# Leaving out empty half tiles of a routed expert's second product on one Trainium2 core

## The chip, the cores and the metric

The kernel runs on 1 core of one Trainium2 chip, alone. The metric is the device time of one execution in microseconds (us), the median of several runs. Engines are named as in the profile: PE is TensorE's matmuls and PEld its weight loads (the two overlap), DVE is VectorE, ACT is ScalarE, POOL is GpSimd, SP is SyncE. A q behind an engine's name (PEldq) stands for its instruction sequencer: register arithmetic, branches and loads of a register from memory.

## What is computed

The reference is one transformer block with adaptive layer norm over x of [2, 2048, 256]: a sliding-window attention (16 heads, window 128), and then a feed-forward part with one shared expert and eight routed ones. The routed part is what the change touches:

```python
logits = xf @ Wg                      # xf: 4096 tokens x 256
idx = jnp.argmax(logits, axis=-1)     # one expert of 8 for each token
final = jnp.zeros_like(xf)
for e in range(8):
    y = geglu(xf, W1[e], W2[e], W3[e])      # gelu(x @ w1) * (x @ w2) @ w3
    final = final + jnp.where((idx == e)[:, None], y, 0.0)
return shared + final
```

W1 and W2 are [256, 1024] per expert and W3 is [1024, 256]. With the inputs that the reference draws, the experts 0 to 7 get 515, 482, 487, 467, 570, 536, 486 and 553 tokens. In tiles of 256 tokens that is 3, 2, 2, 2, 3, 3, 2 and 3 tiles, 20 in all; in halves of 128 tokens it is 5, 4, 4, 4, 5, 5, 4 and 5, 36 in all. So 4 of the 40 halves hold no token: the second half of the third tile of the experts 0, 4, 5 and 7. In order of work these are the tiles 3, 12, 15 and 20.

## The kernel before

There are four stages, which overlap at their seams: projections, attention, the shared expert in 16 tiles of 256 tokens, and the routed experts in 20 tiles. All products are of 32-bit numbers split into a high and a low part, so each product is three matmuls (low by high, high by low, high by high). Each engine has one instruction stream, written out by hand with semaphores between the engines.

While the shared expert's first tiles run, DVE and PE work out the routing. `choose` finds each token's expert, `rank` (PE) counts the tokens ahead of each, and `find_bounds` (DVE, lines 939 to 958) turns the counts per expert, which `rank` leaves in `rows_ps[:, D:D+E]`, into `bounds`: the number of the first tile of each expert, with one more at the end. It is a chain of small instructions, each waiting for the one before (`order.step`). `find_slots`, `mark_high`, `mark_parts` and `mark_low` follow in later steps of the same program, in between the DVE work that each piece of the shared expert needs (`product`, `low_product`, `add_shared`).

In the routed stage (`experts`, line 1328 on) each of PE, ACT, DVE and POOL runs `tiles`: for each expert it loads `first` and `end` from `bounds` into registers, runs `body` for the first tile, and then a loop of `body` for the others. Expert 0 to 5 are in a hardware loop of two experts a turn, 6 and 7 are written out. The body for one tile of 256 tokens (two parts of 128, `SUB` = 2; `KF` = 8 pieces of the inner dimension) is:

- PE: for j of 0 to 7 the gate and up products (12 matmuls each, `products`, lines 502 to 504), into a ring of four PSUM buffers; then 4 transposes of the next tile's rows (L1514); then the second product ("down", lines 1536 to 1538): for k of 0 to 7 it waits for `a_ready` of piece k and does 3 matmuls for each of the two parts c, so 48 in all. Part c goes to its own PSUM bank `y_ps[:, c]`.
- ACT: for each j gelu (L1446), then the high part of the piece before (L1441). DVE: for each j the product of gelu and up (L1475), then the low part of the piece before (L1469), which raises `a_ready`. In the first tile of every expert but the last, ACT and DVE also split an eighth of the next expert's weights for each j (L1454 and L1482). The last low part comes behind the last such split.
- DVE behind that: the low part of the next tile's rows (L1464, raises `h_ready`, for which PE's next tile waits), the gates (L1496), and when PE has raised `y_done` the gated result (L1502, raises `y_used`) and the sum (L1505).
- POOL: gathers rows by indirect DMA, scatters results, and loads weights.

Of the kernel before, what the change touches and what calls it, by code (L numbers as in the profile page):

```python
# [24 lines left out]
I32 = mybir.dt.int32  # L25
U32 = mybir.dt.uint32
ALU = mybir.AluOpType
ACT = mybir.ActivationFunctionType
AX = mybir.AxisListType
ds = bass.ds  # L30

P = 128
B, S, D = 2, 2048, 256
# [4 lines left out]
KF = F // P  # L38
E = 8
CHUNKS = T // P  # L40
TILE = 256
SUB = TILE // P
# [16 lines left out]
HALVES = SUB * (TILES_MAX + 1)  # L59
# [472 lines left out]
def attend(nc, g, dram, t, p_sems):  # L532
# [285 lines left out]
    def vector(dve):  # L818
# [120 lines left out]
        def find_bounds():  # L939
# [16 lines left out]
            order.step(nc.vector.tensor_scalar(bounds[:, 1:], tile_sums[:, at, E0:], 1.0, None, ALU.add))  # L956
            order.step(nc.vector.tensor_scalar(g.starts[:], bounds[:, 0:E], -1.0, float(TILE), ALU.add, ALU.mult))
            nc.vector.tensor_copy(g.bounds[:], bounds[:]).then_inc(s["bounds_ready"], 1)

# [348 lines left out]
def weights(g, slot, which, k, cols, n):  # L1308

    at = which * KD * F + k * n  # L1310
    cols = slice(at + cols.start, at + cols.stop)
    return g.w_hi[slot][:, cols], g.w_lo[slot][:, cols]
# [14 lines left out]
def experts(nc, g, dram, s_shared):  # L1327
# [12 lines left out]
    def tiles(eng, body, before=None):  # L1340

        def expert(e, slot, more):
            first = eng.value_load(g.bounds[0:1, ds(e, 1)], min_val=1, max_val=TILES_MAX)
            end = eng.value_load(g.bounds[0:1, ds(e + 1, 1)], min_val=2, max_val=1 + TILES_MAX)
            if before:
                before(e)
            body(first, slot, e + 1 if more else None)
            with eng.If(end > first + 1):  # L1350
                with eng.Fori(first + 1, end) as i:
                    body(i, slot, None)

        with eng.Fori(0, E // 2 - 1) as k:
            for u in range(2):
                expert(2 * k + u, (u + 1) % 2, True)
        for e in (E - 2, E - 1):
            expert(e, (e + 1) % 2, e < E - 1)
# [6 lines left out]
    def pool(pool):  # L1365
# [22 lines left out]
        pool.wait_ge(s["nothing_yet"], 2)  # L1388
        pool.wait_ge(s_shared["bounds_ready"], 1)
        pool.wait_ge(g.ids_ready, 1)  # L1390
# [6 lines left out]

        def body(i, slot, nxt):
            at, after = pool.snap(pool.to_reg(i * SUB - SUB)), pool.snap(pool.to_reg(i * SUB))
# [33 lines left out]
    def scalar(act):  # L1433
# [3 lines left out]

        def body(i, slot, nxt):
            def high(j):
# [21 lines left out]
    def vector(dve):  # L1461
# [3 lines left out]

        def body(i, slot, nxt):
            def low(j):
# [41 lines left out]
    def tensor(pe):  # L1509
# [7 lines left out]

        def body(i, slot, nxt):
            for j in range(KF):
# [9 lines left out]
            pe.wait_ge(s["y_used"], i)  # L1529
            for k in range(KF):  # L1530
                pe.wait_ge(s["a_ready"], KF * i + k + 1 + 4)
                w_hi, w_lo = weights(g, slot, 2, k, slice(0, D), D)
                for c in range(SUB):
                    cols = slice(c * P, (c + 1) * P)
                    out = y_ps[:, c, 0:D]
                    nc.tensor.matmul(out, a_lo[:, k, cols], w_hi, start=(k == 0), stop=False)  # L1536
                    nc.tensor.matmul(out, a_hi[:, k, cols], w_lo, start=False, stop=False)  # L1537
                    ins = nc.tensor.matmul(out, a_hi[:, k, cols], w_hi, start=False, stop=(k == KF - 1))  # L1538
            ins.then_inc(s["y_done"], 1)

        pe.wait_ge(s_shared["mul_done"], KF * STEPS)
        pe.wait_ge(s_shared["lo_split"], len(SPLIT_AT) + len(SPLIT_NEXT))
        tiles(pe, body, lambda e: pe.wait_ge(s["lo_split"], e + 1))

# [3 lines left out]
class Globals:  # L1548


    def for_all(self, t):
# [15 lines left out]
        self.held_all = t.sb("held_all", [P, E], BF16)  # L1567
        self.bounds = t.sb("bounds", [P, E + 1], I32)
        self.ahead = t.sb("ahead", [P, P], BF16)
        self.ones = t.sb("ones", [P, P], BF16)  # L1570
# [212 lines left out]
```

## Time and profile before

| | us |
|---|---|
| median of 3 runs | 1122.12 |
| lowest and highest run | 1121.47, 1124.99 |
| the profiled execution | 1123.68 |
| its span in the profile | 1122.1 |
| PE busy | 1043.3 (93%) |
| PEld busy | 968.5 (86%) |
| DVE busy | 793.4 (71%) |
| ACT busy | 618.7 (55%) |
| POOL busy | 515.9 (46%) |

The times in the views are those of one profiled execution, counted from the start of its span; 1.6 us of its 1123.68 lie outside of the span. A matmul record lasts about 0.28 us, but the next one starts 0.118 us later: they are pipelined, so what a matmul costs is the distance of two starts, and an idle time of PE in a view is counted from the modelled end of the one before and is 0.16 us shorter than the hole in the row of starts. Idle time of an engine other than the one that sets the pace costs nothing. The routed stage is the part from about 757 us to the end. The view of one line's instructions also shows the sequencer's work that no other view shows.

### The profile page before, as it was taken

The page shows a single profiled execution, that of the slowest core. Times are in us where ns is not written, and L with a number is a line of the kernel's source. Part 1 is how long each engine was busy: PE and PEld are TensorE (multiplying, and loading weights), DVE is VectorE, ACT ScalarE, POOL GpSimd, SP SyncE. Part 2 cuts the span into 40 slices and gives each one's busy share as a digit, 9 for nine tenths or more (in the row PEclk, how much of TensorE's full clock was granted, in tenths as well). Part 3 has the DMA queues.
Part 4 walks back from the last instruction along what each step waited for, and adds up shares of the span by engine and source line. Part 5 has one row for each costly group of instructions (what it writes and reads, how often), then busy time and mean ns, then how long its engine had stood idle before and what let it go on. Part 6 is the DMA issues. An engine that isn't in the chain of part 4 may idle for free.

```text
span 1122.1 us, 29889 instructions
## 1 busy us (share of the span) xinstructions
PE 1043.3 (93%) x10749; PEld 968.5 (86%) x10750; DVE 793.4 (71%) x1802; ACT 618.7 (55%) x1617; POOL 515.9 (46%) x982
## 2 busy tenths in 40 slices
PE   4989799999999997898999999999999999999995
PEld 4887577777777776888999999999999999999995
DVE  5997799999999998457654444447577766657553
ACT  3665688888888887422433333335365544535332
POOL 5664267777777776300010000023556566555442
PEclk9999899999999998899999999999999999999998
DMA  5998744554755440040140101014143244141110
GB/s 163 314 314 301 208 130 132 149 145 130 237 153 143 135 132 16 11 145 20 39 142 30 34 24 39 29 39 145 53 151 114 91 159 159 47 159 44 48 44 28
DMA packets 130016, 128.93 MB, mean 115 GB/s; under 512 B 9456, under 2 KB 119024, under 8 KB 129904
## 3 DMA queue, kind: packets, MB, share of 16 engines
q1 hardware_dynamic: 118240, 89.17, 26.2%
q0 software_dynamic: 11664, 38.28, 10.0%
q8 instruction: 69, 1.13, 0.4%
q14 instruction: 43, 0.35, 0.1%
HBM read 89.66 MB, written 37.75 MB: 114 GB/s over the span
## 4 chain that ended last, share of the span: by engine, by line
PE 53%; DVE 1%; issue 0%; POOL 0%; ACT 0%; POOLq 0%; DVEq 0%; ACTq 0%
PE s_ps L502 11%; PE s_ps L504 11%; PE s_ps L503 11%; PE pt_ps L1537 3%; PE pt_ps L1536 3%; PE pt_ps L1538 3%; PE pt_ps L1211 2%; PE pt_ps L1213 2%; PE pt_ps L1212 2%; PE o_ps L1514 1%; PE o_ps L1251 1%; POOL out_dram L1379 0%; DVE high_is L980 0%; DVE chunk_at L986 0%; DVE gated_y L901 0%
## 5 line engine op out<-in xcount | busy, mean ns | idle before, releaser
L502 PE MATMUL s_ps<-s_h_hi,w_lo 128*128 128x256 f32 x1152 | 325.8, 283 | 1.3 <-issue 1.1
L503 PE MATMUL s_ps<-s_h_lo,w_hi 128*128 128x256 f32 x1152 | 323.5, 281 | 0.0
L504 PE MATMUL s_ps<-s_h_hi,w_hi 128*128 128x256 f32 x1152 | 323.0, 280 | 0.0
L502 PEld LDWEIGHTS s_ps<-s_h_hi,w_lo 128*128 128x128 f32 x1152 | 217.2, 189 | 2.0 <-issue 1.9
L503 PEld LDWEIGHTS s_ps<-s_h_lo,w_hi 128*128 128x128 f32 x1152 | 217.8, 189 | 0.1
L504 PEld LDWEIGHTS s_ps<-s_h_hi,w_hi 128*128 128x128 f32 x1152 | 217.8, 189 | 0.0
L131 POOL TENSOR_TENSOR scrap<-scrap 128x1 f32<-128x1 f32 x130 | 38.9, 306 | 318.9 <-PE o_ps L1251 176.9
L675 POOL TENSOR_SCALAR_AFFINE_SELECT pt_prev<-pt 128x1024 f16<-128x1024 f16 x128 | 139.7, 1091 | 83.3 <-DVE pt L834 56.4
L1446 ACT ACTIVATE gelu<-s_ps 128x256 f32<-128x256 f32 x160 | 61.2, 382 | 177.6 <-PE s_ps L504 176.5
L786 ACT ACTIVATE gelu<-s_ps 128x256 f32<-128x256 f32 x128 | 49.2, 384 | 195.5 <-PE s_ps L504 195.5
L894 DVE TENSOR_TENSOR a<-gelu,s_ps 128x256 f32<-128x256 f32 x128 | 53.8, 421 | 141.9 <-ACT gelu L786 140.6
L733 ACT ACTIVATE probs<-s_ps,neg_max 128x128 f32<-128x128 f32 x512 | 146.5, 380 | 13.9 <-DVE neg_max L829 11.9
L1475 DVE TENSOR_TENSOR a<-gelu,s_ps 128x256 f32<-128x256 f32 x160 | 66.9, 418 | 78.5 <-ACT gelu L1446 78.5
L1147 PE MATMUL o_ps<-v_win,pt 128*128 128x49 bf16 x512 | 82.7, 185 | 27.5 <-DVE inverse_sums L843 26.7
L824 DVE COPY_PREDICATED s_ps<-pick,s_ps 128x512 f32<-128x512 uint32 x128 | 87.2, 682 | 9.2 <-PE s_ps L1101 9.2
L829 DVE TENSOR_REDUCE neg_max<-s_ps 128x4 f32<-128x512 f32 x128 | 88.4, 691 | 4.4
L1536 PE MATMUL pt_ps<-w_hi,a_lo 128*128 128x256 f32 x320 | 91.5, 286 | 0.0
L1147 PEld LDWEIGHTS o_ps<-v_win,pt 128*128 128x128 f16 x512 | 52.1, 102 | 45.3 <-issue 39.6
L1537 PE MATMUL pt_ps<-w_lo,a_hi 128*128 128x256 f32 x320 | 89.9, 281 | 0.0
L1538 PE MATMUL pt_ps<-w_hi,a_hi 128*128 128x256 f32 x320 | 89.9, 281 | 0.0
L1116 PE MATMUL pt_ps<-ident,probs 128*128 128x128 f32 x512 | 83.5, 286 | 2.7 <-DVE pt L834 2.7
L1148 PE MATMUL o_ps<-v_win,pt 128*128 128x49 bf16 x512 | 82.6, 185 | 0.0
(243 smaller groups left out, 3215.9 us busy)
## 6 DMA issues: line engine op xcount, KB each, us to landing
w_raw_next<-in_W POOLq DMA_DIRECT2D x21, 1024.0 KB, 7.2
qk_scratch<-qk_hilo SPq DMA_DIRECT2D x16, 1024.0 KB, 4.3
q_stack<-qk_scratch SPq DMA_DIRECT2D x128, 128.0 KB, 3.0
k_stack<-qk_scratch SPq DMA_DIRECT2D x128, 128.0 KB, 3.1
v_scratch<-v_rows SPq DMA_DIRECT2D x16, 400.0 KB, 2.6
v_win<-v_scratch SPq DMA_DIRECT2D x32, 200.0 KB, 3.5
x_res<-in_x SPq DMA_DIRECT2D x16, 256.0 KB, 2.8
h_rows_scratch<-h SPq DMA_DIRECT2D x32, 128.0 KB, 3.0
```

Of the source, the lines that this page charges most:

```text
L502: nc.tensor.matmul(out, l_lo, r_hi, start=(i == 0), stop=False)
L503: nc.tensor.matmul(out, l_hi, r_lo, start=False, stop=False)
L504: last = nc.tensor.matmul(out, l_hi, r_hi, start=False, stop=(i == n - 1))
L675: nc.gpsimd.affine_select(out=pt_prev[:, slot].rearrange("p s h t -> p (s h) t"), in_=pt[:, slot].rearrange("p s h t -> p (s h) t"), compa ...
L733: ins = nc.scalar.activation(probs[:, slot, i], own[:, i], ACT.Exp, bias=neg_max[:, slot, i:i + 1])
L824: nc.vector.copy_predicated(own, pick, prev).then_inc(s["joined_ready"], 1)
L829: nc.vector.tensor_reduce(neg_max[:, n % RING, :], quad(n)[0], AX.X, ALU.max, negate=True).then_inc(s["max_ready"], 1)
L1116: ins = nc.tensor.transpose(pt_ps[:, n % 2, i * P:(i + 1) * P], probs[:, n % RING, i], g.ident[:])
L1147: nc.tensor.matmul(out, pt[:, slot, 1, i], own, start=True, stop=False)
L1536: nc.tensor.matmul(out, a_lo[:, k, cols], w_hi, start=(k == 0), stop=False)
L1537: nc.tensor.matmul(out, a_hi[:, k, cols], w_lo, start=False, stop=False)
L1538: ins = nc.tensor.matmul(out, a_hi[:, k, cols], w_hi, start=False, stop=(k == KF - 1))
```

## The change

It has two parts. `find_bounds` gets seven more DVE instructions, which work out for each expert a limit: twice its first tile's number, plus its count of halves, less 2. It is kept in a new small tensor `limits`. And the routed body of PE computes the down product half by half: first all eight pieces of c = 1, if the tile's second half is below the limit, and then all eight pieces of c = 0. PE loads the limit into a register at the start of each expert, behind `first` and `end`. The other engines' code is as before but for an unused argument; POOL waits for `bounds_ready` of 2 instead of 1.

```diff
@@ find_bounds (DVE)
             order.step(nc.vector.tensor_scalar(g.starts[:], bounds[:, 0:E], -1.0, float(TILE), ALU.add, ALU.mult))
+            order.step(nc.vector.tensor_scalar(tiles[:], rows_ps[:, D:D + E], float(P - 1), None, ALU.add))
+            order.step(nc.vector.tensor_copy(whole[:], tiles[:]))
+            order.step(nc.vector.tensor_scalar(whole[:], whole[:], P.bit_length() - 1, None,
+                                               ALU.logical_shift_right))
+            order.step(nc.vector.tensor_copy(tiles[:], whole[:]))
+            order.step(nc.vector.tensor_scalar(tiles[:], tiles[:], 1.0, -float(SUB), ALU.max, ALU.add))
+            order.step(nc.vector.scalar_tensor_tensor(tiles[:], bounds[:, 0:E], float(SUB), tiles[:],
+                                                      ALU.mult, ALU.add))
+            nc.vector.tensor_copy(g.limits[:], tiles[:]).then_inc(s["bounds_ready"], 1)
             nc.vector.tensor_copy(g.bounds[:], bounds[:]).then_inc(s["bounds_ready"], 1)
@@ tiles (each engine)
-            if before:
-                before(e)
-            body(first, slot, e + 1 if more else None)
+            limit = before(e) if before else None
+            body(first, slot, e + 1 if more else None, limit)
@@ body (PE)
             pe.wait_ge(s["y_used"], i)
-            for k in range(KF):
-                pe.wait_ge(s["a_ready"], KF * i + k + 1 + 4)
-                w_hi, w_lo = weights(g, slot, 2, k, slice(0, D), D)
-                for c in range(SUB):
-                    cols = slice(c * P, (c + 1) * P)
-                    out = y_ps[:, c, 0:D]
+
+            def down(c, done):
+                cols = slice(c * P, (c + 1) * P)
+                out = y_ps[:, c, 0:D]
+                for k in range(KF):
+                    pe.wait_ge(s["a_ready"], KF * i + k + 1 + 4)
+                    w_hi, w_lo = weights(g, slot, 2, k, slice(0, D), D)
                     nc.tensor.matmul(out, a_lo[:, k, cols], w_hi, start=(k == 0), stop=False)
                     nc.tensor.matmul(out, a_hi[:, k, cols], w_lo, start=False, stop=False)
                     ins = nc.tensor.matmul(out, a_hi[:, k, cols], w_hi, start=False, stop=(k == KF - 1))
-            ins.then_inc(s["y_done"], 1)
+                if done:
+                    ins.then_inc(s["y_done"], 1)
+
+            for c in range(SUB - 1, 0, -1):
+                with pe.If(limit > i * SUB - SUB + c):
+                    down(c, False)
+            down(0, True)
@@ tensor
-        tiles(pe, body, lambda e: pe.wait_ge(s["lo_split"], e + 1))
+        def before(e):
+            limit = pe.value_load(g.limits[0:1, ds(e, 1)], min_val=1, max_val=HALVES)
+            pe.wait_ge(s["lo_split"], e + 1)
+            return limit
+        tiles(pe, body, before)
```

PE's instructions at the start of the down product of a routed tile, before the change:

```order
L1514 MATMUL o_ps<-ident,rows 128x128 x3
L1536 MATMUL pt_ps<-w_hi,a_lo 128x256 [waits e_a_ready,e_y_used]
L1537 MATMUL pt_ps<-w_lo,a_hi 128x256
L1538 MATMUL pt_ps<-w_hi,a_hi 128x256
L1536 MATMUL pt_ps<-w_hi,a_lo 128x256
L1537 MATMUL pt_ps<-w_lo,a_hi 128x256
L1538 MATMUL pt_ps<-w_hi,a_hi 128x256
L1536 MATMUL pt_ps<-w_hi,a_lo 128x256 [waits e_a_ready]
```

The same place with the change:

```order
L1522 MATMUL o_ps<-ident,rows 128x128 x3
L1552 ISA [waits e_y_used]
L1552 COMPARE_AND_BRANCH
L1545 MATMUL pt_ps<-w_hi,a_lo 128x256 [waits e_a_ready]
L1546 MATMUL pt_ps<-w_lo,a_hi 128x256
L1547 MATMUL pt_ps<-w_hi,a_hi 128x256
L1545 MATMUL pt_ps<-w_hi,a_lo 128x256 [waits e_a_ready]
```

Three matmuls now stand between the waits for two pieces where six stood, and a register operation and a branch stand ahead of the first.

PE's sequencer at the start of an expert, before the change (`bounds` is loaded for `first` and for `end`):

```order
L1345 TENSOR_LOAD bounds
L1345 ISA x2
L1346 ISA
L1346 TENSOR_LOAD bounds
L1346 ISA x2
L1522 ISA [waits e_h_ready,e_lo_split]
L502 MATMUL s_ps<-s_h_hi,w_lo 128x256 [waits e_mul_done]
```

And with the change:

```order
L1355 ISA
L1355 TENSOR_LOAD bounds
L1355 ISA x2
L1560 REGISTER_ALU
L1560 TENSOR_LOAD limits
L1560 ISA x2
L1530 ISA [waits e_h_ready,e_lo_split]
L502 MATMUL s_ps<-s_h_hi,w_lo 128x256 [waits e_mul_done]
```

A third load, with the same register work around it as the second, stands ahead of the expert's first matmul.

DVE at the end of `find_bounds`, with the change (before it, `starts` is followed by `bounds` at once, and that by the product of L894):

```order
L957 TENSOR_SCALAR starts<-bounds_f 128x8 [waits route_own]
L958 TENSOR_SCALAR tiles<-rows_ps 128x8 [waits route_own]
L959 CAST whole<-tiles 128x8 [waits route_own]
L960 TENSOR_SCALAR whole<-whole 128x8 [waits route_own]
L962 CAST tiles<-whole 128x8 [waits route_own]
L963 TENSOR_SCALAR tiles<-tiles 128x8 [waits route_own]
L964 SCALAR_TENSOR_TENSOR tiles<-bounds_f,tiles 128x8 [waits route_own]
L966 CAST limits<-tiles 128x8 [waits route_own]
```

Seven instructions are put in, each behind a wait for the one before.

## Rows read from the trace of the kernel before

**Rows 1.** Stretch: length; busy PE, PEld, DVE, ACT, POOL (instructions); granted clock; DMA.

```profile
770.00:1112.00 342.00, 338.98 (x2867) 338.36 (x2865) 220.77 (x520) 154.32 (x377) 181.09 (x292) 1.00 0.29 100
```

**Rows 2.** The page, part 5: a down-product line (count; busy, mean ns; idle before).

```profile
L1536 PE MATMUL pt_ps<-w_hi,a_lo 128*128 128x256 f32 x320 | 91.5, 286 | 0.0
```

**Rows 3.** Timeline (start, length), tile 2: PE and DVE around the down product's start.

```profile
788.06 0.36 PE L1536 MATMUL pt_ps<-w_hi,a_lo 128*128 128x256 f32 x1
788.26 0.28 PE L1537 MATMUL pt_ps<-w_lo,a_hi 128*128 128x256 f32 x1
...
789.80 0.69 DVE L1464 TENSOR_TENSOR s_h_lo<-o_ps,s_h_hi 128x512 fp32r<-128x512 f32 x1
```

**Rows 4.** Timeline, tiles 1 and 10: down product's start, DVE's last low part.

```profile
770.52 0.37 PE L1536 MATMUL pt_ps<-w_hi,a_lo 128*128 128x256 f32 x1
...
773.50 0.41 DVE L1469 TENSOR_TENSOR a_lo<-a,a_hi 128x256 fp32r<-128x256 f32 x1
...
928.38 0.37 PE L1536 MATMUL pt_ps<-w_hi,a_lo 128*128 128x256 f32 x1
...
931.63 0.42 DVE L1469 TENSOR_TENSOR a_lo<-a,a_hi 128x256 fp32r<-128x256 f32 x1
```

**Rows 5.** Timeline of DVE, tile 20: the gated result.

```profile
1109.29 0.69 DVE L1502 TENSOR_TENSOR gated_y<-pt_ps,gates 128x512 f32<-128x512 f32 x1 [2.56 <-PE pt_ps L1538]
```

**Rows 6.** One line's sequencer work (count: duration ns; first, last start): expert changes.

```profile
L1345 PEldq TENSOR_LOAD <-bounds x1: 300/300/300, 844.9 to 844.9; - x1
...
L1346 PEldq TENSOR_LOAD <-bounds x1: 300/300/300, 845.7 to 845.7; - x1
...
L1522 PEldq FUSED_REGOPS  x1: 37/37/37, 846.4 to 846.4; - x1
...
L1522 PEldq FUSED_REGOPS  x1: 37/37/37, 881.1 to 881.1; - x1
```

**Rows 7.** Timeline of PE: routed stage entry, changes to experts 2 and 3.

```profile
758.75 0.38 PE L502 MATMUL s_ps<-s_h_hi,w_lo 128*128 128x256 f32 x1 [1.09 <-issue]
...
846.53 0.38 PE L502 MATMUL s_ps<-s_h_hi,w_lo 128*128 128x256 f32 x1
...
881.38 0.28 PE L502 MATMUL s_ps<-s_h_hi,w_lo 128*128 128x256 f32 x1
```

**Rows 8.** Timeline of DVE at the end of `find_bounds`, and of PE behind it.

```profile
502.06 0.17 DVE L957 TENSOR_SCALAR starts<-bounds_f 128x8 f32<-128x8 f32 x1
502.27 0.17 DVE L958 CAST bounds<-bounds_f 128x9 int32<-128x9 f32 x1
502.35 0.42 DVE L894 TENSOR_TENSOR a<-gelu,s_ps 128x256 f32<-128x256 f32 x1
...
511.47 0.58 PE L1211 MATMUL pt_ps<-w_hi,a_lo 128*128 128x256 f32 x1 [3.01 <-DVE gated_y L901]
```

**Rows 9.** Timeline of PE: two other waits before 560 us.

```profile
432.60 0.20 PE L1147 MATMUL o_ps<-v_win,pt 128*128 128x49 bf16 x1 [2.04 <-DVE inverse_sums L843]
...
550.95 0.39 PE L1211 MATMUL pt_ps<-w_hi,a_lo 128*128 128x256 f32 x1 [0.98 <-DVE gated_y L901]
```

**Rows 10.** Stretches of PE behind waits: busy (matmuls), granted clock.

```profile
432.60:435.00 2.40, 2.40 (x31) 0.50 0.16 54
...
511.50:514.00 2.50, 2.50 (x12) 0.50 0.31 105
550.90:553.00 2.10, 2.05 (x17) 1.00 0.22 74
```

**Rows 11.** One line's sequencer work: a loop's branch; the start of tile 4.

```profile
L1351 PEldq COMPARE_BRANCH  x1: 221/221/221, 791.8 to 791.8; - x1
...
L1522 PEldq ALU_OP  x2: 32/34/36, 811.2 to 811.9; - x2
...
L1531 PEldq EVENT_SEMAPHORE  x1: 51/51/51, 820.9 to 820.9; - x1
...
822.88 0.36 PE L1536 MATMUL pt_ps<-w_hi,a_lo 128*128 128x256 f32 x1
```

More of the change, by code:

```diff
@@ L1346, in expert @@
             end = eng.value_load(g.bounds[0:1, ds(e + 1, 1)], min_val=2, max_val=1 + TILES_MAX)
-            if before:
-                before(e)
-            body(first, slot, e + 1 if more else None)
+            limit = before(e) if before else None
+            body(first, slot, e + 1 if more else None, limit)
             with eng.If(end > first + 1):
                 with eng.Fori(first + 1, end) as i:
-                    body(i, slot, None)
+                    body(i, slot, None, limit)
         with eng.Fori(0, E // 2 - 1) as k:
@@ L1388, in pool @@
         pool.wait_ge(s["nothing_yet"], 2)
-        pool.wait_ge(s_shared["bounds_ready"], 1)
+        pool.wait_ge(s_shared["bounds_ready"], 2)
         pool.wait_ge(g.ids_ready, 1)
@@ L1396, in pool, with body @@
         gather("h_rows", index_h, rows, "rows_in")
-        def body(i, slot, nxt):
+        def body(i, slot, nxt, limit):
             at, after = pool.snap(pool.to_reg(i * SUB - SUB)), pool.snap(pool.to_reg(i * SUB))
@@ L1436, in evacuate_h, with body @@
             nc.scalar.activation(h_hi[:], h_ps[:], ACT.Copy).then_inc(s["h_hi_ready"], 1)
-        def body(i, slot, nxt):
+        def body(i, slot, nxt, limit):
             def high(j):
@@ L1464, in rest_of_h, with body @@
             nc.vector.tensor_tensor(h_lo[:], h_ps[:], h_hi[:].bitcast(F32), ALU.subtract).then_inc(s["h_ready"], 1)
-        def body(i, slot, nxt):
+        def body(i, slot, nxt, limit):
             def low(j):
@@ L1516, in transpose_h, with body @@
             ins.then_inc(s["h_transposed"], 1)
-        def body(i, slot, nxt):
+        def body(i, slot, nxt, limit):
             for j in range(KF):
@@ L1568, in for_all @@
         self.bounds = t.sb("bounds", [P, E + 1], I32)
+        self.limits = t.sb("limits", [P, E], I32)
         self.ahead = t.sb("ahead", [P, P], BF16)
```

## The prediction, made before the changed kernel ran

> **What bounds the kernel.** I read the busy times of the last 342 us first. PE is busy for 338.98 of 342.00 us in the routed stage, with the granted clock at 1.00, and started 2867 matmuls, one each 0.119 us; DVE is busy for 221 and ACT for 154 [rows 1]. The reader is to see that PE has no hole here, so that a matmul taken away is time won, and that anything which makes PE wait is time lost. The next view is each line's group: one down line ran 320 times, idle before it 0.0 [rows 2]. 320 are 20 tiles x 8 pieces x 2 halves, so no wait for DVE is felt in the down product now. Then I read PE and DVE side by side at the start of the down product, because the change halves the work that stands between two waits there, and the sequencer's own instructions, because the change adds to them.
>
> **What goes away.** Four halves hold no token. Each is 24 matmuls x 0.119 = 2.9 us of PE; in tile 3 the spacing was a little closer, so I take 2.8, and 11.2 for four. In the tiles 3, 12 and 15 the next tile's gate products could be held up by what was hidden so far, `h_ready`: in tile 2, which has the same form, DVE's L1464 ends 789.80 + 0.69 = 790.49, which is 2.43 behind the down product's start of 788.06 [rows 3]. The shortened product ends 2.9 to 3.0 behind that start, so 0.5 is left and nothing is lost. In tile 20, the last, DVE waits 2.56 us for the down product [rows 5], less than the 2.9 that PE saves, so 0.3 of it comes to nothing. The sum is **-11.0** (bounds -10.5 and -11.5).
>
> **The order by halves.** Piece k of the first half can start 3k matmuls behind the down product's start, where it was 6k. The first step is 0.20 and not 0.118 [rows 3], so piece 7, the 22nd matmul, could start at 0.20 + 20 x 0.118 = 2.56. In an ordinary tile DVE's last low part has ended before L1464 starts, 1.74 behind the start [rows 3]; 0.8 us are left. In the first tile of each expert but the last, seven of the 20, the last low part stands behind the last split of the next weights. It ends 773.50 + 0.41 = 773.91 in tile 1, 3.39 behind 770.52, and 932.05 in tile 10, 3.67 behind 928.38 [rows 4]; these are the two ends, and the mean of all seven, read tile by tile in the same view, is 3.52. Before, piece 7 began 5.1 behind the start and nobody noticed. Now PE stands from 2.56 until 3.52 + 0.05 for the semaphore. A first matmul behind a wait is followed at 0.20 to 0.22 where 0.118 is usual, which adds 0.1. That is 1.1 us a tile. All other engines start these tiles from PE's own progress, so their lag stays as it is, and nothing behind it has slack, since PE sets the pace: 7 x 1.1 = **+7.8** (bounds 6.8 and 8.8). Queued behind the wait on PE are the last three matmuls of the first half and the whole second pass; DVE's gated result waits for them. None of the four shortened tiles is one of these seven.
>
> **The third load per expert.** One load with its register work takes 0.75 us of PE's sequencer: the loads for `first` and `end` start at 844.9 and 845.7, and this is a chain that nothing shortens [rows 6]. The last register operation ahead of expert 2 starts at 846.4 and its first matmul 0.1 later, at 846.53 [rows 6, 7]. So that change of expert is already as late as its sequencer, and 0.75 more falls on PE in full. So it is at three of the seven changes. At the change to expert 3 the operation starts at 881.1, and the matmul at 881.38 [rows 6, 7]: 0.2 are spare, and 0.55 remain. In the other three 0.15 to 0.35 are spare, and in the last two, which are written out and have one register operation less, a load takes 0.67. Three times 0.75, and 0.57, 0.54, 0.52 and 0.31 are 4.2; the four that had no hole so far get the 0.1 of a restart. That is **+4.6** (bounds 3.5 and 5.5). At the entry to the routed stage PE already waits 1.09 us for "issue" [rows 7], so the load adds all of its 0.75: **+0.8**.
>
> **The branch in each tile.** It costs a register operation and a branch, with a second branch behind the first half. A taken branch lasts 0.22 [rows 11]. The sequencer is far ahead there: it passes the wait for `y_used` of tile 4 at 820.9, and the down product starts at 822.88 [rows 11], so 2.0 us are in hand and perhaps 0.4 are spent. It wins them back: it went through 12 matmuls between 811.2 and 811.9 [rows 11], 0.06 each, where PE needs 0.118, so 24 matmuls return 1.4. I take **0** (bounds 0 and +3, the latter if 0.15 of each tile shows).
> A rule speaks against this edit. The trace first: the loop's taken branch, which goes back over a whole tile's instructions, lasted 0.22 us, and no hole stood in PE behind it [rows 11]. The Trainium skill, "Runtime: NRT & Kernel Launch", section "Instruction fetch mechanics", says that a taken branch to outside of the loaded instructions waits for a fetch of them. Of the branch here, it would be those of the four skipped halves that are taken over some 50 instructions; by the row they cost nothing, and by the rule a fetch that outlasts the 2.0 us in hand would show.
>
> **The seven DVE instructions.** Each step of that chain takes 0.21 (502.06 to 502.27), the last copy 0.08 (502.27 to 502.35), so 6 x 0.21 + 0.08 = 1.3 us [rows 8]. The product of L894 comes right behind, and DVE is busy without a hole until `gated_y`, for which PE waits 3.01 us up to 511.47 [rows 8]. There is no cover: **+1.3** (bounds 0 and 1.5).
>
> **The clock.** Two holes come into doubt. Behind a wait of 0.98 us the granted clock stayed 1.00; behind one of 2.04 and one of 3.01 it was 0.50, which is 1.2 instead of 2.4 GHz [rows 8 to 10]. 2.5 us at that level lose about 1.2. The waits of 1.1 in the seven tiles are near the first and I give them nothing. The entry's becomes 1.84, near the second: +0 to +1.4. On the other side, the 1.3 us in `find_bounds` lengthen an earlier wait of PE near 506 us, so the low clock may fall there, where it is hidden, and not behind 511: 0 to -1.4. I take **+0.5** for both.
>
> **Sum.** -11.0 + 7.8 + 4.6 + 0.8 + 1.3 + 0.5 = +4.0 us. Against the profiled execution's own 1123.68 that is 1127.7. This execution is 1.6 above the median of the three runs, 1122.12, so for a median I expect 1122.12 + 4.0, about **1126**. The bounds of the terms added at random give +1.5 to +7, so this case alone spans 1123.5 to 1129.
>
> **Rivals.**
> Rival 1, the waits don't show: 1118 or less. If `a_ready` of the last piece came in time, for instance because DVE catches up while PE is held at each change of expert, the 7.8 go and the sum is -3.8, 1118; if the third load hides too, -8.4 or 1114. For it speaks that DVE is busy for only two thirds of the stage [rows 1]. Against it, DVE's work in these seven tiles is a chain that starts from PE's own first product, so a late PE makes it late as well, and the ends of 3.39 to 3.67 are as measured behind PE's start. Chance 0.14, with 0.06 more for a part of it, 1119 to 1123.5.
> Rival 2, the sequencer runs dry: slower, about 1136. If the branches eat the 2.0 us that it has in hand and it doesn't win them back until the end of the down product, each change of expert shows its whole length, which is some 2.0 more on seven changes, or +14; with half of that 1133. It decides at the point where less than about 0.4 of 24 matmuls' 1.4 us comes back. Or each skipped half makes PE wait for the instructions behind it, at most a hole as long as the longest here, 3.01 us [rows 8], so +12, 1138; this is what the rule named above would do, and the unfelt taken branch of [rows 11] leaves it 0.04. Or the clock drops in each of the seven waits, 7 x 1.2 = +8, 1134. Chance 0.17 for the three together.
> Rival 3, the change doesn't do what it says, and no half is left out: 1122.1 + 4.0 + 11.0 = 1137. The limit of expert 0 is 2 x 1 + 5 - 2 = 5, and its third tile asks whether 5 is over 3 x 2 - 2 + 1 = 5, which it isn't, so the half is skipped. Chance 0.03.
>
> **How the numbers follow.** The forecast has 0.60, rival 1 and its part 0.20, rivals 2 and 3 0.20. A measurement of this kernel can't tell less than 0.3%, 3.4 us, from no change: 1118.8 to 1125.5. Faster than that is rival 1, 0.13. Of the forecast's own span about 0.35 lies above 1125.5 and 0.25 below, so slower has 0.35 + 0.20 = 0.55, and the same 0.32. For 8 in 10, I leave out the lower half of rival 1 and the upper part of the rivals 2 and 3: 1117 to 1132.
>
> **What would show it.** The three down lines must count 288 each and not 320. In the tiles 1, 4, 6, 8, 10, 13 and 16 a matmul of line 1545 must wait for DVE's low part, about 0.9 us of idle time each, and in no other tile. At each change of expert the first matmul of L502 must start 0.3 to 0.9 us behind the last one, with idle time from "issue". The tiles 3, 12 and 15 must be shorter by 2.8. `find_bounds` must last 1.3 longer, and PE's wait for `gated_y` must end as much later. The prediction is wrong if the down lines show no idle time (rival 1), or if holes stand behind the branches (rival 2).

## The result, and the profile after

| | before | with the change |
|---|---|---|
| median, us | 1121.76 (10 runs) | 1126.92 (10 runs) |
| lowest to highest, us | 1119.12 to 1124.99 | 1124.92 to 1132.12 |
| profiled execution, and its span | 1123.68, 1122.1 | 1127.51, 1125.9 |
| PE busy | 1043.3 (93%) | 1035.3 (92%) |

The ratio is 1.0058, with a 95% interval of 1.0041 to 1.0075: the change makes the kernel 4.6 to 8.4 us slower, and PE does 8 us less work in a longer time. The medians differ by 5.2 us (1.0046) and the means, 1128.1 and 1121.6, by 6.5; the ratio lies nearer the means. The forecast was 1126 with a range of 1117 to 1132.

The halves are left out as meant. In the changed kernel's page, part 5, the first line of the down product counts 288 where it was 320 [rows 2], and where its idle time was 0.0 it is now 4.1 us, ended by DVE's low part:

```profile
L1545 PE MATMUL pt_ps<-w_hi,a_lo 128*128 128x256 f32 x288 | 84.0, 292 | 4.1 <-DVE a_lo L1477 4.1
```

The view of PE's waits from 755 us on has most of the story (us in total, times, longest). Before, the first line was the entry's 1.1 us alone [rows 7], the second was not there, and the third was the same:

```profile
PE s_ps L502 <- issue: 8.3, 8, 1.9
PE pt_ps L1545 <- DVE a_lo L1477: 4.1, 7, 0.6
PE pt_ps L1220 <- DVE a_lo L888: 0.6, 1, 0.6
```

Seven waits for the low part, as there are experts that split the next weights, and eight waits for "issue", which are the entry and the seven changes of expert. The timeline shows one of the seven, in tile 1 (start, length, what; idle before in brackets). The row 773.13 is piece 6, which came just in time; the row 774.33 is piece 7:

```profile
773.13 0.38 PE L1545 MATMUL pt_ps<-w_hi,a_lo 128*128 128x256 f32 x1
773.35 0.28 PE L1546 MATMUL pt_ps<-w_lo,a_hi 128*128 128x256 f32 x1
773.47 0.28 PE L1547 MATMUL pt_ps<-w_hi,a_hi 128*128 128x256 f32 x1
774.33 0.39 PE L1545 MATMUL pt_ps<-w_hi,a_lo 128*128 128x256 f32 x1 [0.58 <-DVE a_lo L1477]
774.56 0.28 PE L1546 MATMUL pt_ps<-w_lo,a_hi 128*128 128x256 f32 x1
```

And DVE in the same place: the low part stands behind the split of the weights, and ends 773.87 + 0.41 = 774.28, 0.05 ahead of the matmul.

```profile
773.00 0.95 DVE L1490 TENSOR_TENSOR w_lo<-w_raw_next,w_hi 128x768 fp32r<-128x768 f32 x1
773.87 0.41 DVE L1477 TENSOR_TENSOR a_lo<-a,a_hi 128x256 fp32r<-128x256 f32 x1
```

The changes of expert are where the two profiles differ most. These rows of PE's timeline are the entry, the change behind the full tile 5, and the changes behind the shortened tiles 3 and 12. At the change behind tile 5 the matmul was 0.42 behind the last one before, and is now 848.35 - 847.24 = 1.11; behind tile 3 it was 0.11, and is now 811.29 - 809.48 = 1.81:

```profile
759.11 0.38 PE L502 MATMUL s_ps<-s_h_hi,w_lo 128*128 128x256 f32 x1 [1.86 <-issue]
...
809.48 0.28 PE L1547 MATMUL pt_ps<-w_hi,a_hi 128*128 128x256 f32 x1
811.29 0.38 PE L502 MATMUL s_ps<-s_h_hi,w_lo 128*128 128x256 f32 x1 [1.53 <-issue]
...
847.24 0.28 PE L1547 MATMUL pt_ps<-w_hi,a_hi 128*128 128x256 f32 x1
848.35 0.38 PE L502 MATMUL s_ps<-s_h_hi,w_lo 128*128 128x256 f32 x1 [0.83 <-issue]
...
974.05 0.38 PE L502 MATMUL s_ps<-s_h_hi,w_lo 128*128 128x256 f32 x1 [1.41 <-issue]
```

Added up from the starts of PE's matmuls, tile by tile, the profiled executions give this account:

| term | forecast, us | in the two traces, us | how it is read |
|---|---|---|---|
| four halves left out | -11.0 | -10.9 | tiles 3, 12, 15: down products shorter by 2.63, 2.83, 2.88; tile 20: from the down product's start to the gated result 3.58 for 6.11 |
| waits in seven first tiles | +7.8 | +6.5 | their down products last 46.2 for 39.6 in sum |
| entry | +0.8 | +0.8 | 2.14 between two starts for 1.37 |
| seven changes of expert | +4.6 | +7.6 | distances of two starts 8.44 for 1.34, and 0.1 for each of five new restarts |
| `find_bounds` | +1.3 | +1.3 | from its first instruction to the matmul behind `gated_y` 12.53 for 11.23 |
| clock | +0.5 | 0 | granted clock 1.00 behind the entry's wait in this execution |
| sum | +4.0 | +5.3 | measured +5.2 by the medians, +6.5 by the means |

The profiled spans differ by only 3.8, since in this execution `find_bounds` began at 498.4 and not at 500.3, though no instruction ahead of it is changed. In the twelve traces of this case `find_bounds` begins anywhere from 495.9 to 501.2. The account is one of single executions also in the clock: of the ten runs of the changed kernel the four above 1130 us have a mean granted clock of 0.979 to 0.984, and the six others one of 0.985 to 0.987. Where the clock was low in the runs without a profile is not known.

### The profile page after: what moved, and what is told of

Read it like the earlier page. It is cut to its first block, busy times and chain, and to the rows that moved or that the text cites. A ratio compares the mean times of both kernels' runs of the same rounds, so it can differ in the third digit from the quotient of the medians.

```text
span 1125.9 us, 29815 instructions
## 1 busy us (share of the span) xinstructions
PE 1035.3 (92%) x10650; PEld 959.4 (85%) x10654; DVE 796.9 (71%) x1809; ACT 619.8 (55%) x1617; POOL 512.3 (46%) x982
## 4 chain that ended last, share of the span: by engine, by line
PE 44%; DVE 5%; issue 4%; ACT 1%; POOL 0%; DVEq 0%; ACTq 0%; POOLq 0%
PE s_ps L502 10%; PE s_ps L504 9%; PE s_ps L503 9%; PE pt_ps L1545 3%; PE pt_ps L1547 2%; PE pt_ps L1546 2%; PE pt_ps L1220 2%; PE pt_ps L1222 2%; PE pt_ps L1221 2%; DVE w_lo L1490 2%; DVE a L1483 2%; DVE a_lo L1477 1%; PE o_ps L1260 1%; ACT w_hi L1462 0%; PE o_ps L1522 0%
## 5 line engine op out<-in xcount | busy, mean ns | idle before, releaser
L733 ACT ACTIVATE probs<-s_ps,neg_max 128x128 f32<-128x128 f32 x512 | 147.0, 381 | 13.7 <-DVE neg_max L829 10.6
L894 DVE TENSOR_TENSOR a<-gelu,s_ps 128x256 f32<-128x256 f32 x128 | 53.9, 421 | 139.1 <-ACT gelu L786 137.8
L1545 PE MATMUL pt_ps<-w_hi,a_lo 128*128 128x256 f32 x288 | 84.0, 292 | 4.1 <-DVE a_lo L1477 4.1
L1158 PE MATMUL o_ps<-v_win,pt_prev 128*128 128x48 bf16 x512 | 82.3, 184 | 0.0
L1159 PE MATMUL o_ps<-v_minus,pt_prev 128*128 128x48 bf16 x512 | 82.3, 184 | 0.0
```

The costliest lines, as they stand in the source:

```text
L733: ins = nc.scalar.activation(probs[:, slot, i], own[:, i], ACT.Exp, bias=neg_max[:, slot, i:i + 1])
```

## Experiments

Unless the text says otherwise each kernel is the one before or the changed one with a single edit. Ratios are to the kernel before.

**The order by halves alone.**

```diff
-            for k in range(KF):
-                ...
-                for c in range(SUB):
+            for c in range(SUB - 1, -1, -1):
+                for k in range(KF):
+                    ...
```

> The kernel before with one thing of the change: the down product of every routed tile is computed half by half (second half first). No branch, no limit, no third load, nothing left out. Theory A (in the first tile of seven experts the last low part comes 3.3 to 3.7 us behind the start, where the first half wants it at 2.56): each of these seven tiles 0.8 to 1.0 us longer, +6.5 us in all, 1128.3 against a before of 1121.8, seven waits of a down matmul for DVE's low part of 0.5 to 0.7 us idle each and none in the other 13 tiles. Rival B (the time went elsewhere, the waits overlap with something): under +2 us.

Measured: 1130.61, ratio 1.0072 (1.0055 to 1.0090), +6.2 to +10.1 us. In its trace the waits of PE from 755 us on are these:

```profile
PE pt_ps L1536 <- DVE a_lo L1469: 4.1, 7, 0.6
PE s_ps L502 <- issue: 1.1, 1, 1.1
```

The same seven waits as in the changed kernel and nothing else new, so theory A holds. By the medians this one edit costs more than the whole change, 8.4 us against 5.2, though the two intervals overlap. The seven down products are 7.1 us longer here and 6.5 in the changed kernel. The difference is piece 6: in tiles 6, 10 and 16 it is late too, which in the changed kernel it isn't. The row 860.71 is 0.38 behind the start ahead of it, where 0.12 is usual:

```profile
860.33 0.28 PE L1538 MATMUL pt_ps<-w_hi,a_hi 128*128 128x256 f32 x1
860.71 0.39 PE L1536 MATMUL pt_ps<-w_hi,a_lo 128*128 128x256 f32 x1
...
861.91 0.39 PE L1536 MATMUL pt_ps<-w_hi,a_lo 128*128 128x256 f32 x1 [0.58 <-DVE a_lo L1469]
```

**The third load alone.**

```diff
+        def before(e):
+            pe.value_load(g.bounds[0:1, ds(e, 1)], min_val=1, max_val=HALVES)
             pe.wait_ge(s["lo_split"], e + 1)
```

> The kernel before with only a third register load per expert on PE (of bounds again, its value unused). Theory A (the sequencer's chain at a change of expert is as long as the 2.0 us that it has in hand, so one load more is felt): entry hole 1.4 to 2.1 us between the starts of two matmuls, holes of 1.1 us at the changes to experts 2 and 4, 0.9 at the change to expert 1, 0.4 to 0.7 at the other four; +5 us in all, 1126.8. Rival B (the loads are hidden but for the entry): +0.8 us.

Measured: 1127.16, ratio 1.0039 (1.0024 to 1.0054), +2.7 to +6.1 us. Its waits:

```profile
PE s_ps L502 <- issue: 4.8, 8, 1.7
PE pt_ps L1211 <- DVE a_lo L888: 0.6, 1, 0.6
```

4.8 us of "issue" at eight places where there were 1.1 at one. The holes between two starts are 2.03 at the entry and 0.67, 1.07, 0.49, 0.99, 0.61, 0.60 and 0.55 at the changes. Rival B's +0.8 is out. But the hole behind tile 3 is 0.67 here and 1.81 in the changed kernel, which has one load more than before in both. So the load is not all that stands there.

The trace shows one thing more. In the seven first tiles of an expert the last low part on DVE now ends 3.40 or 3.41 behind the down product's start, in all of them, where before it was 3.40 to 3.67 [rows 4]. In tile 10 it ends 934.56 + 0.42 = 934.98, which is 3.40 behind 931.58:

```profile
931.58 0.37 PE L1536 MATMUL pt_ps<-w_hi,a_lo 128*128 128x256 f32 x1
...
934.56 0.42 DVE L1469 TENSOR_TENSOR a_lo<-a,a_hi 128x256 fp32r<-128x256 f32 x1
```

The order of the down product is the old one here, so it is the load alone that makes DVE lag less: it holds PE back at each change of expert, and DVE catches up.

**The seven DVE instructions alone.**

> The kernel before with only the seven DVE instructions in find_bounds. Theory A (no cover: DVE is busy from there to the gated result that PE waits for): +1.3 us, 1123.1, find_bounds 1.3 us longer. Rival B (PE's wait at 508 us absorbs it, or the low clock moves to where it is hidden): 0, or slightly less than before.

Measured: 1123.34, ratio 1.0011 (0.9997 to 1.0024). The times can't tell +1.3 from nothing; the trace can: from the first instruction of `find_bounds` to PE's matmul behind `gated_y` it is 12.55 us, as in the changed kernel, where the kernel before and the two runs above have 11.23 to 11.26. What follows behind that matmul differs from one execution to the next, as the account of the clock below shows. The changed kernel's DVE timeline has the chain's end, with `bounds` 0.08 behind `limits`:

```profile
501.44 0.17 DVE L964 SCALAR_TENSOR_TENSOR tiles<-bounds_f,tiles 128x8 f32<-128x8 f32 x1
501.64 0.17 DVE L966 CAST limits<-tiles 128x8 int32<-128x8 f32 x1
501.72 0.17 DVE L967 CAST bounds<-bounds_f 128x9 int32<-128x9 f32 x1
501.79 0.41 DVE L894 TENSOR_TENSOR a<-gelu,s_ps 128x256 f32<-128x256 f32 x1
```

**All of the change, with nothing left out.** The limit is one higher, so the branch is never taken.

```diff
-tensor_scalar(tiles[:], tiles[:], 1.0, -float(SUB), ALU.max, ALU.add)
+tensor_scalar(tiles[:], tiles[:], 1.0, -float(SUB) + 1.0, ALU.max, ALU.add)
```

> The changed kernel with a limit that is one higher, so that no half is ever left out and the branch over it is never taken; every instruction is there. This is the whole price of the change without its gain. Theory A: the three down lines count 320 again; tiles 3, 12 and 15 last 2.0 us longer than in the changed kernel and not 2.9, since the hole at the change of expert behind them shrinks from 1.6 to 1.8 us back to 0.9 or less; tile 20 gives 2.4 more: +8.4 us against the changed kernel, about 1135. Rival C (the holes of 1.6 to 1.8 have nothing to do with the left-out half): the holes stay, and +11 us, 1138.

Measured: 1135.25, ratio 1.0116 (1.0094 to 1.0139). So the machinery of the change costs 13 us, and the four halves give back 8.3 of it, not 11. In the traces it is 7.8: from the down product's start to the next tile's first matmul the tiles 3, 12 and 15 are 1.6, 1.8 and 1.9 shorter when the half is left out, and tile 20 is 2.5 shorter to the end of the span. The expectation had 2.0 for each of the three. The holes behind tiles 3, 12 and 15 are 0.59, 0.63 and 0.60, for 1.81, 1.69 and 1.55 where the half is left out. The extra 1.0 to 1.2 us belongs to the shortened tile.

This trace also answers a question of the prediction. Its entry to the routed stage is the same as in the changed kernel, 1.85 us of idle time, but here the clock dropped behind it, to 0.50. From the entry's first matmul to the down product of tile 1 it is 13.30 us, and 11.77 in the changed kernel, so the low clock cost 1.5. The rows are one of PE's timeline and one stretch of PE, with the granted clock behind the count of matmuls:

```profile
756.68 0.38 PE L502 MATMUL s_ps<-s_h_hi,w_lo 128*128 128x256 f32 x1 [1.85 <-issue]
...
757.10:760.40 3.30, 3.30 (x18) 0.50 0.23 79
```

**Shortened tiles without a branch.** Two things could make that extra 1.0: something about time (the down product is too short to hide the register work) or something about the jump (instructions fetched late).

```diff
+            if more:            # every tile of an expert but its first
+                ...             # the old loop for c = 0 alone
+            else:
+                ...             # the old loop
```

> The kernel before, but in every tile that is not an expert's first the second half of the down product is left out by the program itself, with no branch and no third load (so its output lacks these halves; 12 tiles are shorter by 24 matmuls). It asks what makes the hole of 1.6 to 1.8 us behind a shortened tile. Theory A (PE's sequencer can't start the register work of the next expert before DVE's last low part, 1.7 to 1.8 us behind the down product's start, and this work takes 2.0 to 2.4 us; the shortened down product lasts 2.95): holes between two starts of about 0.95 us at five of the changes of expert and 1.3 at the two at the end of a loop turn, where before had 0.12 to 0.42. Rival D (a taken branch waits for instructions to be fetched): no branch is taken here, so the holes stay at 0.12 to 0.42. Time by A: 1122 - 12 x 2.9 + 7 x 0.8 + 0.4 = 1093; by D 1087.

Here halves that hold tokens are left out too, so the output is not that of the reference; the run is for its trace. Measured: 1097.09 in one run, against 1122.06. The holes behind the shortened tiles are 0.92, 1.35, 0.81, 1.27, 0.76, 0.92 and 0.75, so they are there without any branch over the half, and theory A holds in its mechanism; D, holes of 0.12 to 0.42 and 1087, is out. The time is 4 above A's 1093. From tile 1's down product to the end of the span the trace is 27.3 us shorter than before, where A had 28.8, since a half gives 2.8 and not 2.9 and the last one 2.5; the rest of the 4 lies ahead of that or in the scatter of a single run. The rows of this run's timelines at its tile 3, DVE and PE:

```profile
804.15 0.99 DVE L1469 TENSOR_TENSOR a_lo<-a,a_hi 128x256 fp32r<-128x256 f32 x2
...
806.16 0.28 PE L1539 MATMUL pt_ps<-w_hi,a_hi 128*128 128x256 f32 x1
807.08 0.38 PE L502 MATMUL s_ps<-s_h_hi,w_lo 128*128 128x256 f32 x1 [0.64 <-issue]
```

And the operations of PE's sequencer there, one group each with its start and end: the first at the loop's end, and the last ahead of the matmul at 807.08.

```profile
L1351 PEldq ALU_OP  x1: 32/32/32, 805.2 to 805.2; - x1
...
L1522 PEldq FUSED_REGOPS  x1: 37/37/37, 807.0 to 807.0; - x1
```

The last low part ends 804.15 + 0.99 = 805.14, and the sequencer's next register operation, the loop's counter, starts at 805.2. This is no accident of one tile. In all twelve shortened tiles of this run, and in all four of the changed kernel, the counter starts 0.05 or 0.06 behind the low part's end, and it follows the low part where that moves: 1.68 and 1.74 behind the down product's start in tile 3 here, 1.80 and 1.86 in the changed kernel. From there the register work of an expert takes 1.9 us, up to 807.08. The changed kernel has the same at tile 3, with a load more. DVE's timeline there:

```profile
807.49 0.99 DVE L1477 TENSOR_TENSOR a_lo<-a,a_hi 128x256 fp32r<-128x256 f32 x2
808.54 0.69 DVE L1472 TENSOR_TENSOR s_h_lo<-o_ps,s_h_hi 128x512 fp32r<-128x512 f32 x1
```

And its sequencer, in the same view as above: the loop's counter, the load of `limit`, and the last register operation ahead of the matmul at 811.29:

```profile
L1359 PEldq ALU_OP  x1: 32/32/32, 808.5 to 808.5; - x1
...
L1560 PEldq TENSOR_LOAD <-limits x1: 302/302/302, 810.3 to 810.3; - x1
...
L1530 PEldq FUSED_REGOPS  x1: 42/42/42, 811.2 to 811.2; - x1
```

The low part ends at 808.48, the register work runs from 808.5 to 811.3, which is 2.75 us, and the down product's last matmul starts at 809.48. In a full tile the low part comes 1.7 us behind the start too, but there are 5.6 us of matmuls, and the counter starts 3.5 to 3.7 behind the start, so the sequencer is 2 us ahead of PE when it gets to the end; in a shortened one it is 0.9 to 1.1 ahead.

The branch itself lasted 0.21 us when it was taken:

```profile
L1552 PEldq COMPARE_BRANCH  x1: 210/210/210, 804.8 to 804.8; - x1
```

The Trainium skill, "Runtime: NRT & Kernel Launch", section "Instruction fetch mechanics", warns of a stall where a taken branch leaves the loaded instructions. In this kernel's runs no such stall is seen at these jumps; what stood behind them was the register work.

**The old order in first tiles.** From here on the edits look for a version that keeps the gain. The changed kernel, but a tile that also splits the next weights does both halves piece by piece, with no branch.

```diff
+            if nxt is not None:
+                ...             # the old loop, both halves
+                return
             for c in range(SUB - 1, 0, -1):
```

> The changed kernel, but the first tile of each expert that also splits the next weights keeps the old order (both halves piece by piece, no branch); these tiles have a full second half. Theory A (the waits for the last low part are the cost of the order by halves): no such wait left, each of the seven tiles 0.8 to 1.0 us shorter, -6.5 us against the changed kernel, about 1120.4. Rival B: within 2 us of the changed kernel.

Measured: 1121.19, ratio 0.9998 (0.9985 to 1.0010). That is 5.7 us under the changed kernel. PE's waits for the low part are gone from the routed stage, and those for "issue" stay as they were:

```profile
PE s_ps L502 <- issue: 8.3, 8, 1.8
PE pt_ps L1220 <- DVE a_lo L888: 0.6, 1, 0.6
```

**The loads in the middle of a tile.** On top of that, PE loads an expert's `end` and `limit` in its first tile, ahead of the gate product of j = 4.

```diff
             for j in range(KF):
+                if j == 4 and e is not None:
+                    end = pe.value_load(g.bounds[0:1, ds(e + 1, 1)], ...)
+                    limit = pe.value_load(g.limits[0:1, ds(e, 1)], ...)
```

> The same as the run with the old order in first tiles, and PE loads the expert's end and limit in the middle of its first tile (behind four of the eight gate products) and not at the change of expert; only the first tile's number is loaded there. Theory A (the register work at the change is what PE waits for, and in the middle of a tile the sequencer has 2 us in hand): the holes at the changes of expert shrink to 0.2 us or less behind full tiles and 0.3 behind shortened ones, the entry's from 2.1 to 0.7; -8 us against the kernel with the old order in first tiles: about 1112.5, faster than the kernel before by 9 us. Rival C (loads cost PE the same wherever they stand): no change to the run before.

Measured: 1112.46, ratio 0.9915 (0.9902 to 0.9929), and 1111.87 when it was run again beside a later one. The holes at the changes are 0.12 behind full tiles and 0.30, 0.24 and 0.26 behind shortened ones, and the entry's is 0.67. Of the "issue" time 0.4 us is left:

```profile
PE s_ps L502 <- issue: 0.4, 1, 0.4
```

So a load in the middle of a tile costs PE nothing: tile 1 takes 11.76 us from its first matmul to its down product, as before the change. At a change of expert that already has a hole it costs its full length: behind tile 3 the two loads made 1.81 out of 0.30. Rival C is out.

With PE no longer held at the changes, DVE's lag in the first tiles is back, and more. In tile 10 the last low part ends 929.02 + 0.42 = 929.44, which is 3.86 behind the down product's start; in the run before, with the same order and the loads at the change, it was 3.41. The order of the first tiles is the old one, so nothing waits for it:

```profile
925.58 0.37 PE L1566 MATMUL pt_ps<-w_hi,a_lo 128*128 128x256 f32 x1
...
929.02 0.42 DVE L1481 TENSOR_TENSOR a_lo<-a,a_hi 128x256 fp32r<-128x256 f32 x1
```

**The limits worked out later.** The seven instructions go from `find_bounds` to a step of their own behind `keep_list`.

> The same again, and the limits are worked out nine program steps later, behind keep_list, where DVE waits for ACT and PE does not wait for DVE. Theory A (the chain in find_bounds costs its 1.3 us because DVE has no slack there): -1.3 us, about 1111.2. Rival B (it was absorbed there already): the same time as the run before.

Measured: 1112.76, ratio 0.9919 (0.9905 to 0.9932), so nothing is gained. The stretch behind `find_bounds` has its 11.25 us back, but there is a new wait of PE, 1.31 between two starts where the kernel beside it had none. It is ended by `gated_y`, and the timeline of DVE and PE shows why: the chain stands right ahead of it on DVE.

```profile
535.24 0.17 DVE L971 CAST limits<-tiles 128x8 int32<-128x8 f32 x1
535.32 0.69 DVE L901 TENSOR_TENSOR gated_y<-pt_ps,gate_b 128x512 f32<-128x512 f32 x1
...
536.07 0.39 PE L1226 MATMUL pt_ps<-w_hi,a_lo 128*128 128x256 f32 x1 [1.03 <-DVE gated_y L901]
```

My expectation looked for a step in which DVE waits for ACT, and left out what DVE has to do in it.

**The limits four steps later still.**

```diff
-            if k == LIST_AT + CHUNKS // PART + 3:
+            if k == LIST_AT + CHUNKS // PART + 7:
                 find_limits()
```

> The kernel of the run with late limits, with the limits worked out four program steps later still: in a step of the shared expert in which DVE has neither a gated result nor a weight split to do and waits 1.4 us for ACT, against 1.3 us of chain. In the run before, the chain stood right ahead of gated_y, for which PE then waited 1.3 us. Theory A (what a chain on DVE costs is set by what stands behind it): from the start of find_bounds to the end of the shared expert's last matmul 1.3 us less than with the chain inside find_bounds, no new hole of PE, about 1111.2 against 1112.5 of the kernel with mid-tile loads. Rival B (any place costs 1.3): 1112.5.

Measured: 1110.53, ratio 0.9901 (0.9875 to 0.9928), beside 1111.87, ratio 0.9912 (0.9888 to 0.9936), for the kernel with the chain in `find_bounds`, whose expectation was:

> The kernel with mid-tile loads and the old order in first tiles once more, on the same chip as the one beside it, so that 1.3 us can be told. Theory A: 1.3 us above the one beside it; rival B: the same.

The medians differ by 1.3, which the scatter of six runs each can't prove, so the gain in the kernel's time is not shown; the traces show that the cost of the chain is gone from its place. Here the stretch behind `find_bounds` is 11.24 us, for 12.52 in the one beside it, and PE waits for `gated_y` only at the two places where it did before. The chain fills the time in which DVE waits for ACT, and the last of it ends 540.60 + 0.17 = 540.77, 0.06 ahead of the next `a`. The two profiled executions don't show the gain in their spans, 1110.4 here and 1109.4 beside it: the clock was low behind the wait for `gated_y` here, and not there. The chain on DVE:

```profile
539.04 0.42 DVE L888 TENSOR_TENSOR a_lo<-a,a_hi 128x256 fp32r<-128x256 f32 x1
539.38 0.16 DVE L963 TENSOR_SCALAR tiles<-rows_ps 128x8 f32<-128x8 f32 x1
...
540.60 0.17 DVE L971 CAST limits<-tiles 128x8 int32<-128x8 f32 x1
540.83 0.42 DVE L894 TENSOR_TENSOR a<-gelu,s_ps 128x256 f32<-128x256 f32 x1
```

This is the version that beats both kernels: 1110.5 against 1121.1 before, 10.6 us or 1.0%.

## Why the prediction was right, and which of its steps was not

**The direction and the size** held: 1126 was forecast and 1126.92 measured, slower with the larger chance. But of its terms two were off, with opposite signs, so the sum is nearer than its parts.

**What goes away** (-11.0, in the traces -10.9) was right in each part, also in that the last tile's half brings 2.5 instead of 2.9, and that `h_ready` holds up nobody. As the gain of the change it is not the whole matter, as the next but one point shows.

**The order by halves** (+7.8, measured +6.5) had the right mechanism, tiles and number of waits, as the run with the order alone shows; its size was taken too large by 1.2. The forecast took it that DVE's lag behind PE stays as it was, with the words "so their lag stays as it is". It shrank in the tiles where it was largest: in tile 10 the last low part came 3.40 behind the down product's start, where it had been 3.67 [rows 4], and in the mean of the seven 3.37 for 3.52, which is 1.0 of the 1.2. The run with the third load alone shows the cause: there too the lag is 3.40 in all seven, and it is up to 3.86 when two of the loads leave the change of expert. The load holds PE back and DVE catches up, the thing that rival 1 said and the prediction denied. The run with the order alone, in which PE is not held there, still has a lag of 3.6 in three tiles, and so its waits for piece 6.

**The third load** (+4.6 at the changes, +0.8 at the entry) is the step that failed. The entry is right, and the changes behind full tiles nearly: 0.59 to 0.63 behind tiles 3, 12 and 15 when nothing is left out, and 1.10 at the two ends of a loop turn. Seven such changes come to 4.2, for the forecast's 4.6; it took three changes as already late, where only two had a hole, and behind tile 3 the load adds 0.5 and not 0.75. Behind the three shortened tiles the forecast had 0.65 to 0.85, and the holes are 1.55 to 1.81. What it had wrong is the spare time behind a shortened tile. It took 0.15 to 0.35 us from full tiles, as it took "2.0 us are in hand" of the branch: the sequencer's lead for something that is there at the end of a down product, whatever its length. In a shortened tile the sequencer stands at the last piece's wait until DVE's low part is there, and then has 0.9 us of matmuls ahead of it for 2.75 us of register work. Against the same kernel with nothing left out the three holes are 3.2 us longer in sum, and the term is 7.6 for 4.6: this is the largest error of the prediction. It named the point, in rival 2, but made it depend on the branches and gave it to all seven changes.

**The branch** (0) was right: no hole stands behind it in full tiles, and the run without it has holes behind shortened tiles all the same, 0.75 to 1.35 with one load less.

**The DVE chain** (+1.3) was right to 0.1, with no cover, as said.

**The clock** (+0.5) is neither confirmed nor refuted. In the profiled execution the entry's wait grew to 1.86 us of idle time and the granted clock stayed 1.00 behind it, so nothing was lost there:

```profile
759.00:761.00 2.00, 1.89 (x16) 1.00 0.39 131
```

In the run with nothing left out a wait of 1.85 at the same place was followed by the lower level and cost 1.5 us, so the forecast's "+0 to +1.4" for the entry is about what these traces show, and the 0 in the account is one case of it. Of the other place, behind the wait for `gated_y`, the traces with the chain in `find_bounds` show three outcomes: the clock was low for as long as before in the changed kernel, for twice as long in the run with the chain alone, and not at all in the second run of the kernel with mid-tile loads. It was also low for twice as long in the run of shortened tiles, which has no chain, so these differences can't be laid to the chain.

**The signs.** The prediction wanted the first matmul at a change of expert 0.3 to 0.9 us behind the last one; it is 1.55 to 1.81 behind the shortened tiles, which is the failed step, and 1.10 at the ends of a loop turn, where its own terms (a hole of 0.42 and a load of 0.75) already say 1.2. The idle time of the seven waits is 0.6 each and not the 0.9 that it named, for tiles that are 0.8 to 1.0 longer.

**The rivals.** Rival 1 is out by the seven waits, though DVE did catch up a little, rival 3 by the count of 288. Rival 2 is out in its price, 1136, but a part of it is what happened at three places. With the measured terms the forecast would have been 1122.1 + 5.3 = 1127.4.

## What to carry to other kernels

Work that is left out on the engine that sets the pace is worth less than its own time where the sequencer has register work behind it; here halves of 2.6 to 2.9 us gave 1.6 to 1.9. Ask which wait is the last that holds the sequencer, how long the register work behind that wait is, and how many matmuls are left to hide it. Place loads of registers where the engine has a full queue and nothing depends on them, not between two loops; here two loads moved by a half tile gave 8.7 us. And before a loop is turned inside out, count what stands between two waits for another engine: the old order hid a lag of 3.7 us under 5.1 us of matmuls, and the new one had 2.6.

## What the runs showed of the hardware

A register load on PE's sequencer takes 0.30 us at nearly all of the changes of expert, with single ones of 0.47 to 0.55 elsewhere, in the runs with shortened tiles and with mid-tile loads. It is 0.75 with the register operations around it, and three of them in a row take 2.75 with the loop's end. A compare and branch of PE takes 0.07 to 0.09 us when it falls through, and 0.21 to 0.23 when it is taken.

At the end of a full down product the sequencer is about 2 us ahead of PE: the loop's counter starts 3.5 to 3.7 us behind the down product's start, and its last matmul 5.4 to 5.7 behind it. But the register operation behind the last matmul that waits for another engine did not start until that wait was over (808.48 and 808.5; 805.14 and 805.2; 0.05 or 0.06 us behind it in all sixteen shortened tiles of these two runs). Why this is so these runs don't show.

The idle time of PE in one wait does not settle its clock. At the entry 1.86 us were followed by a granted clock of 1.00, the 2.4 GHz level, in the changed kernel, and 1.85 us by 0.50, the 1.2 GHz level, in the run with nothing left out. Behind the wait of 3.0 us for `gated_y` the clock was low within 2 us in eleven of the twelve traces, and stayed 1.00 in the second run of the kernel with mid-tile loads. Idle times of 0.8 to 1.5 us at the changes of expert left it at 1.00 in the changed kernel.
